# An adapter's maximum over partitions on GpSimd instead of TensorE, and its split behind x3's

**Profile.** The page is one execution under the profiler, slowest core; times in us unless marked ns, Lnnn a source line. Parts: engine busy times, 40 slices in busy tenths (PEclk is TensorE's granted clock), DMA queues, the critical chain, the costliest instruction groups (busy, mean ns, idle before and its releaser), DMA issues.

```text
span 1323.9 us, 22846 instructions
## 1 busy us (share of the span) xinstructions
PE 1265.8 (96%) x7025; PEld 648.3 (49%) x7026; DVE 681.2 (51%) x1673; ACT 528.7 (40%) x607; POOL 0.3 (0%) x6
## 2 busy tenths in 40 slices
PE   3789999999999999999998999999999999999987
PEld 1344545554545555454544545555554555545443
DVE  4865366335537345554674536435455436355352
ACT  4772554116244225624655243225252234161431
POOL 0000000000000000000000000000000000000000
PEclk8789999999999999999999999999999999999999
DMA  7603853345363354636554363263463263553611
GB/s 271 229 1 67 200 181 67 75 116 155 70 190 64 64 166 106 191 80 180 185 155 116 64 199 61 59 189 83 80 191 78 52 189 64 120 158 73 190 33 33
DMA packets 216070, 160.37 MB, mean 121 GB/s; under 512 B 198032, under 2 KB 198160, under 8 KB 206832
## 3 DMA queue, kind: packets, MB, share of 16 engines
q1 hardware_dynamic: 207408, 97.17, 33.3%
q10 hardware_dynamic: 8640, 62.92, 12.2%
HBM read 95.57 MB, written 16.78 MB: 85 GB/s over the span
## 4 chain that ended last, share of the span: by engine, by line
PE 70%; issue 6%; DVE 5%; ACT 4%; DVEq 4%; ACTq 3%; DMA 3%; SPq 0%
PE psY L1141 34%; PE psZ L1265 21%; PE psS L1133 4%; PE psY L1155 3%; PE psZ L1271 3%; DMA x2T<-parts 3%; DVEq L717 2%; PE psZ L1100 2%; DVE xs L800 1%; ACT parts L467 1%; ACT x3T L474 1%; DVE w L700 1%; DVE xs L787 1%; ACTq L526 1%; DVEq L268 1%
## 5 line engine op out<-in xcount | busy, mean ns | idle before, releaser
L1141 PE MATMUL psY<-w,x1T 128*128 128x512 f16 x1584 | 357.9, 380 | 0.0
L1141 PE MATMUL psY<-w,x3T 128*128 128x512 f16 x1488 | 331.4, 379 | 4.1 <-DVE xs L787 3.2
L1265 PE MATMUL psZ<-w,x2T 128*128 128x512 f16 x1296 | 291.7, 379 | 5.0 <-DMA x2T<-parts 5.0
L1141 PEld LDWEIGHTS psY<-w,x1T 128*128 128x128 f16 x1584 | 152.4, 98 | 174.8 <-issue 9.6
L1141 PEld LDWEIGHTS psY<-w,x3T 128*128 128x128 f16 x1488 | 144.3, 98 | 186.7 <-DVE xs L787 16.6
L1265 PEld LDWEIGHTS psZ<-w,x2T 128*128 128x128 f16 x1296 | 122.3, 98 | 151.4 <-issue 12.8
L772 DVE SCALAR_TENSOR_TENSOR parts<-xs,scale,parts 128x1024 f16<-128x1024 f32 x96 | 123.3, 1284 | 102.4 <-ACT parts L467 102.4
L700 DVE SCALAR_TENSOR_TENSOR w<-raw,wscale,w 128x2048 f32 (+1 forms) x64 | 147.7, 2346 | 39.1 <-ACT w L423 39.1
L423 ACT ACTIVATE w<-raw,wscale 128x2048 f32 (+1 forms) x64 | 124.7, 1995 | 89.9 <-DVE wscale L660 80.4
L467 ACT ACTIVATE parts<-xs,scale 128x1024 f16<-128x1024 f32 x96 | 110.2, 1148 | 64.0 <-DVE scale L739 55.2
L474 ACT ACTIVATE x3T<-xs 128x1024 bf16<-128x1024 f32 x30 | 31.7, 1057 | 240.3 <-DVE xs L800 240.3
(11 more groups left out here) (161 smaller groups left out, 863.6 us busy)
## 6 DMA issues: line engine op xcount, KB each, us to landing
raw<-in_W ACTq DMA_DIRECT2D x60, 1024.0 KB, 7.6
xs<-in_x SPq DMA_DIRECT2D x64, 256.0 KB, 3.5
out<-xs SPq DMA_DIRECT2D x64, 256.0 KB, 3.0
w<-in_W SPq DMA_DIRECT2D x8, 1024.0 KB, 7.7
raw<-in_W SPq DMA_DIRECT2D x4, 1024.0 KB, 11.5
w<-in_W SPq DMA_DIRECT2D x64, 16.0 KB, 2.1
w<-in_A SPq DMA_DIRECT2D x1, 640.0 KB, 3.6
w<-in_A SPq DMA_DIRECT2D x1, 544.0 KB, 11.7
```

The lines of the kernel that those rows point to most:

```text
L1141: nc.tensor.matmul(psY[:, n * BANK:n * BANK + BANK], xt[:, xp, k, :], w[:, wp, k * D + n * BANK:k * D + n * BANK + BANK], start=(k == 0 an ...
L1265: last = nc.tensor.matmul(psZ[:, cols], xT[1][:, xp, k, :], weights2(v, wp, k, n), start=start, stop=stop)
```

**Starting point.**

- time, median of 3 runs: 1325.97 us (1325.72 to 1329.53)
- profiled execution: time / span: 1325.67 us / 1323.9 us
- TensorE matmul busy: 1265.8 us (96%)
- VectorE busy: 681.2 us (51%)
- ScalarE busy: 528.7 us (40%)
- GpSimd busy: 0.3 us, 6 instructions
- chain of work that ended last: TensorE 70%, issue 6%, VectorE 5%, ScalarE 4%

**Reference program.**

```python
x = x + einsum('bct,bcd->bdt', x, W0[id16])                       # layer 0
x = x + x @ W1.T + ((x @ A1[id3]) @ B1.T) * 0.5                   # layer 1, low rank
x = x + einsum('bsi,boi->bso', x, W2[id16])                       # layer 2, one adapter a batch
x = x + x @ W3.T + 2 * gated_top2_low_rank(x, Wr, A3, B3, id8)    # layer 3
```

**Patch.** VectorE takes the maximum by partition as before, in the tiles that have a new adapter. GpSimd then multiplies the column by one and does `partition_all_reduce`; TensorE's transpose and matmul and VectorE's reduction of the row are gone in all tiles of the loop. The adapter's scale is computed behind x3's scale, and all four chunks of the split stand behind x3's split, on both engines.

```diff
             with pool.Fori(2, NT) as t:
+                n, prior, _ = new_adapter(pool, t, 0)
+                with pool.If(n > 0):
+                    over_partitions(at_adapter(prior))
                 second, prior, _ = new_adapter(pool, t, 1)
...
                     act.wait_ge(l3_done, t)
                     bound_adapter(prior, over_x3T, [3])
-
-                    act.wait_ge(l2_done, mixed + t)
-                    high_adapter(prior, slot, [0, 1])
                 row_bound(2, t)
                 high_part(2, t)
                 copy_lowT(t + 1)
                 with act.If(n > 0):
-                    high_chunks(slot, [2, 3])
+                    high_adapter(prior, slot, range(NCHUNK))
...
-            def next_scale(t, n, prior, slot):
-
-                with dve.If(n > 0):
-                    weight_max(at_adapter(prior), 0)
-                dve.drain().then_inc(tmax_ready, 1)
-                dve.wait_ge(trow_done, t)
-                nc.vector.tensor_reduce(wrow[:, :], psU[0:1, ROW_AT:ROW_AT + P], X, ALU.max).then_inc(trowmax_ready, 1)
-                with dve.If(n > 0):
-                    dve.wait_ge(tcast_done, t)
-                    dve.sem_inc(wall_ready, 1)
-                    weight_scale_of(at_adapter(prior), psU[:, CAST_AT:CAST_AT + 1], slot + SLOT)
-                    adapter_low(prior, slot, [0])
+            def weight_scale_end(prior, slot):
+
+                dve.wait_ge(wall_ready, prior)
+                weight_scale_of(at_adapter(prior), wall[:, 0:1], slot + SLOT)
...
                 make_out(t - 1)
-                next_scale(t, n, prior, slot)
+                with dve.If(n > 0):
+                    weight_max(at_adapter(prior), 0)
                 add_x3(t, False)
                 make_low(t + 1)
                 row_scale(2, t)
+                with dve.If(n > 0):
+                    weight_scale_end(prior, slot)
                 split_low(2, t)
                 with dve.If(n > 0):
-                    adapter_low(prior, slot, range(1, NCHUNK))
+                    adapter_low(prior, slot, range(NCHUNK))
                 second_adapter(t + 1)
...
-            def next_row(t):
-                pe.wait_ge(tmax_ready, t)
-                nc.tensor.transpose(psU[0:1, ROW_AT:ROW_AT + P], wmax[:, 0:1], ident).then_inc(trow_done, 1)
-
-            def next_cast(t):
-                pe.wait_ge(trowmax_ready, t)
-                nc.tensor.matmul(psU[:, CAST_AT:CAST_AT + 1], ones[:, :], wrow[:, :], start=True, stop=True
-                                 ).then_inc(tcast_done, 1)
...
-                layer2_half(t, variant, 0, x1_next)
-                if x1_next:
-                    next_row(t)
-                layer2_half(t, variant, 1, x1_next)
+                layer2_half(variant, 0)
+                layer2_half(variant, 1)
```

More of the change, by code:

```diff
@@ L207, in cond_stack_kernel @@
         wscale_ready = sem("wscale_ready")
-        tmax_ready, trow_done, trowmax_ready, tcast_done = (
-            sem(n) for n in ("tmax_ready", "trow_done", "trowmax_ready", "tcast_done"))
         transpose_due = sem("transpose_due")
@@ L586, in next_adapter @@
                 a = adapter_id(t + 1, 0)
-                mixed = act.value_load(ctl[0:1, VARIANT, bass.ds(t, 1)], min_val=0, max_val=3) >> 1
                 with act.If(n > 0):
                     load_adapter(prior, a)
-                return n, prior, slot, mixed
+                return n, prior, slot
             def x2_parts(t):
@@ L595, in x2_parts, with tile_step @@
                 high_part(1, t)
-            def tile_step(t, n, prior, slot, mixed):
+            def tile_step(t, n, prior, slot):
                 x2_parts(t)
@@ L671, in weight_scale_by_tensor @@
                 weight_scale_of(i, psU[:, CAST_AT:CAST_AT + 1], col)
-            def next_scale(t, n, prior, slot):
-                with dve.If(n > 0):
-                    weight_max(at_adapter(prior), 0)
-                dve.drain().then_inc(tmax_ready, 1)
-                dve.wait_ge(trow_done, t)
-                nc.vector.tensor_reduce(wrow[:, :], psU[0:1, ROW_AT:ROW_AT + P], X, ALU.max).then_inc(trowmax_ready, 1)
-                with dve.If(n > 0):
-                    dve.wait_ge(tcast_done, t)
-                    dve.sem_inc(wall_ready, 1)
-                    weight_scale_of(at_adapter(prior), psU[:, CAST_AT:CAST_AT + 1], slot + SLOT)
-                    adapter_low(prior, slot, [0])
+            def weight_scale_end(prior, slot):
+                dve.wait_ge(wall_ready, prior)
+                weight_scale_of(at_adapter(prior), wall[:, 0:1], slot + SLOT)
             def second_scale(prior, slot):
                 weight_max(at_adapter(prior), 0)
-                dve.wait_ge(wall_ready, prior)
-                weight_scale_of(at_adapter(prior), wall[:, 0:1], slot + SLOT)
+                weight_scale_end(prior, slot)
             def low_parts(i, src, hi, lo, n, scale_ap, hi_done, hi_base, lo_done, chunks):
@@ L1242, in weights2, with layer2_half @@
                 return w2[:, at:at + BANK]
-            def next_row(t):
-                pe.wait_ge(tmax_ready, t)
-                nc.tensor.transpose(psU[0:1, ROW_AT:ROW_AT + P], wmax[:, 0:1], ident).then_inc(trow_done, 1)
-            def next_cast(t):
-                pe.wait_ge(trowmax_ready, t)
-                nc.tensor.matmul(psU[:, CAST_AT:CAST_AT + 1], ones[:, :], wrow[:, :], start=True, stop=True
-                                 ).then_inc(tcast_done, 1)
-            def layer2_half(t, variant, n, adapter_next):
+            def layer2_half(variant, n):
                 for v in range(4):
@@ L1257, in layer2_half @@
                         for k in range(K):
-                            if n == 1 and k == 2 and adapter_next:
-                                next_cast(t)
                             for i, (xp, wp) in enumerate(PASSES):
```

**After the run.** The edit cost 1.6% of the run time.

The changed kernel takes 1348.51 us (1344.82 to 1351.17, four runs) against 1326.71 us of the kernel before in the same comparison: a ratio of 1.0159, 95% interval 1.0144 to 1.0175. The profiled execution took 1346.16 us, its span is 1344.1 us, 20.2 us more than before.

What follows compares the result with a forecast made beforehand. The prediction took TensorE to bound the main loop, other engines costing time only where it waits. Adapter tiles +21 us, 15 others -7.5, and 1 or 2 back in a tile or two gave near 1340 us, range 1322 to 1372.

Steps and rivals of the forecast that it cites:

- TensorE's gain of 0.5 us in each tile: Layer 2 without one transpose and two one-column matmuls: about 0.5 us back in each of 30 tiles, 15 us in all.
- GpSimd within its 11 us: GpSimd has some 11 us between the maximum by partition and its use behind x3's scale; beyond, each microsecond costs 15.
- A net loss of 1.1 to 1.7 us in an adapter tile: Four chunks ahead of x2: TensorE goes on 1.1 to 1.7 us later, the 0.5 us already taken off.
- the estimate: Adapter tile: x3 near 320.6, ScalarE's high halves from about 324.8 to 325.4, the first done by 327.
- 15 adapter tiles times 1.4: The sum's term for the later x2 in tiles that split a new adapter: +21 us.
- A tile or two that waited for the old slot: A tile or two that wait longer for the old slot before the change would give back 1 or 2 us.
- GpSimd's unknown price: No row prices GpSimd's reduction in this kernel, so the upper end of the range was set wide.
- The way to faster: VectorE's extra chunk finds unseen slack, for instance by earlier high halves; TensorE's 15 us remain: 1311 us; faster 0.16.

**Why the prediction was right in its direction and too small.**

The main cause: in the 15 tiles that prepare a new adapter, all four chunks of VectorE's low half (9.14 us) now stand between x3's split and x2, where there were three (6.87 us). x2 comes late and TensorE, which runs almost without gaps otherwise, waits 2.38 us for it in each: 35.8 us of new waits. With the maximum back on TensorE and the split moved alone, the wait was the same 2.38 us and the kernel took 1369.7 us; with the fourth low half cut to 64 columns the wait was 0.31 us and the kernel took 1322.0.

- TensorE's gain of 0.5 us in each tile: right. Plain tiles went from 38.68 to 38.17 us.
- GpSimd within its 11 us: right. From VectorE's maximum to the end of the reduction it took 7.05 us (312.78 to 319.83), 4.4 us before its use. The Trainium skill, "GPSIMD Engine Reference", section "4.1 Engine selection", names GpSimd, and not VectorE, for a reduction along the partitions. TensorE's way was the shorter one here: from the maximum by partition to the first use of the result it took 4.8 us (312.40 to 317.21 in the kernel before) and GpSimd's 7.1 us in the same place. With the maximum alone on GpSimd and the split in its old place the kernel took 1362.2 us, since x3 then waited for GpSimd; it is only behind x3 that the longer way is hidden.
- A net loss of 1.1 to 1.7 us in an adapter tile, from VectorE's fourth chunk: the mechanism was right, the size a little short. At full clock such a tile went from 38.95 to 40.73 us, +1.78. The chunks began 6.86 us behind x3's start (321.04 to 327.90); the estimate had taken 6.2 to 6.8, and the measured start is just past its end. What x3's earlier start won was lost again: from layer 1's first matmul, x3 began after 0.29 us instead of 1.73, but the chunks behind it after 7.15 instead of 7.13. Before, ScalarE had two high halves done by 322.04, ahead of x3; now it begins them behind x3's own high half (325.61), and VectorE waits for the first. No run tried to have that one earlier.
- What the sum lacked: the price of the gap itself. After a wait of 2.4 us TensorE's granted clock stood at half in 5 of 14 such tiles, and 30 matmuls took 8.18 us instead of 6.47. With nine matmuls whose result nobody reads put into the wait, x2 as late as ever, the clock held and the kernel took 1338.6 us: 9.9 of the 21.8 us that the change costs are this. The term "15 adapter tiles times 1.4", +21 us, was mis-sized mainly by this: in the profiled run those tiles cost some 26 us at full clock and 9.9 more at half.
- A tile or two that waited for the old slot give back 1 or 2 us: one did, 2.9 us, where the low-rank input had come late because ScalarE's first high halves had waited 9.4 us for layer 2 to leave the slot. Four waits for x2's transposition, 2.8 us in all, went too, and a new wait of 0.9 came; no term held these, and no run shows why.
- The forecast of 1340 us: close to the 1338.6 at full clock, in part by luck. Its terms add up to 1338; the adapter tiles' 5 us too few stand against 3 to 4 us more that went in waits and 3 us by which the profiled run happened to reach the loop sooner. And the range reached to 1372 for GpSimd's unknown price, which then cost nothing behind x3; the measured time lies in it for another reason, the clock.
- The way to faster, VectorE's extra chunk finding slack: there was none. The rows before showed it: x2 was done (336.89) 0.06 us ahead of TensorE's next matmul (336.95).

The two halves of the change need each other and still lose: alone they cost 34.8 us (GpSimd) and 42.2 us (the move), together 21.8.

**What to carry to other kernels.**

Where the gapless engine goes on right behind another's result (here 0.06 us after x2), that other has no slack, however low its share of busy time (VectorE's is 51% here): work added ahead of the hand-over passes on in full, and work that starts earlier wins nothing if the next operand comes no sooner. Price a gap on TensorE at more than its length: look at the granted clock behind it, and if the gap can't be removed, try matmuls that keep it busy. A slower engine for a small reduction is fine if the result is needed late; check what had to move for that.

**What the runs showed of the hardware that was not expected.**

Gaps of TensorE of 2.4 us among otherwise dense matmuls were followed by half clock in some tiles and not in others of the same run, and a gap of 3.3 us ahead of the last tile's layer 2 was followed by it in the changed kernel (48 matmuls took 11.8 us) and not in the kernel before (10.4); in the changed kernel's single runs the mean granted clock of 0.980 goes with 1344.8 us, 0.974 with 1350.9 us. None of the gaps of 0.3 to 0.5 us ahead of layer 3 was followed by a slow row. What decides between two like gaps the traces don't show. And GpSimd's reduction of one column has a record of 0.41 us, but 6.2 us stand between it and the instruction before it on GpSimd ("issue"), in all 15 of the profiled run (6.03 to 6.70): the latency to reckon with is some 7 us, and the busy time of 9.3 us for 15 of them tells nothing of it.
